# Expert-tile table built in two parts in a two-layer attention and mixture-of-experts kernel

### Which function is being tuned?

```python
x = x + L0_xattn(layernorm(x), ctx, hash_q, hash_k, ...)   # 16 heads of 8, hash mask
x = x + L0_ffn(layernorm(x), W_router, ...)                # top 2 of 8, relu(x @ W1[e] + b1) @ W2[e] + b2, width 512
x = x + L1_xattn(layernorm(x), ctx, ...)                   # 16 heads of 64, causal
x = x + L1_ffn(layernorm(x), W_gate, ...)                  # top 2 of 8, (silu(x @ Wg[e]) * (x @ Wu[e])) @ Wd[e], width 352
```

### What was edited?

Five of the 15 double tiles now come from a first table, made from the counts after the sixth batch (`first_table`); only whole pieces of 256 rows are taken for it. The other 10 doubles and 9 singles come from a second table after the last batch (`later_table`). In layer 0 the five tiles are woven into the last batch's program on every engine; in layer 1 they follow the last prefix sum on TensorE, ahead of the second table's wait. The clearing now covers 384 rows of each expert from the end after the seventh batch, all on SyncE's queue behind the first five tiles' loads, and the last batch's scatters wait for it. The expert buffers (`xt`, `ex`, `ht`, `sg`, `ye`) get their own memory, and the last batch uses other PSUM banks. `tile_up`, `tile_down`, `copy_x`, `relu`, `silu`, `gate`, `take_y` and `send_y` hold the old loop's bodies for one tile.

```diff
--- before.py
+++ after.py
 C1 = -(-F1 // P)
 FP1 = C1 * P
-ND, NS = 15, 9
+NA, NB_, NS = 5, 10, 9
+ND = NA + NB_
 NU = ND + NS
...
             for w in range(2):
                 sp.dma_start(stage[:, w, :], a["w1p"][:, w * 1024:(w + 1) * 1024]).then_inc(s[f"w1p_in{w}"], 16)
 
+            def tile(l, t, words):
+
+                k, n = t % 4, lanes(t)
+                if t >= 4:
+                    sp.wait_ge(*after(l, "e_x", t - 3))
+                    sp.wait_ge(*after(l, "e_dst", t - 3))
+                row = sp.value_load(tile_row[0:1, l, t:t + 1], min_val=0, max_val=ROWS - 2 * P)
+                src = xs[l][bass.ds(row, n * P), :].rearrange("(t p) d -> p t d", p=P)
+                sp.dma_start(xt[:, k, 0:n, :], src).then_inc(s[f"xe_in{k}"], 16)
+                if first_in_word(t):
+                    words.append(word_of(sp, l, t))
+                if t >= 4:
+                    sp.wait_ge(*after(l, "e_h", t - 3))
+                m = 2 * F1 if l else F0
+                src = a["wgu" if l else "w1"][:, bass.ds(expert(words[-1], t) * m, m)]
+                sp.dma_start(w_up[:, k, 0:m], src).then_inc(s[f"we_in{k}"], 16)
+
             def tiles(l):
 
+                words = []
+                sp.wait_ge(s["table_ready"], tables(l, 0))
+                for k in range(2):
+                    sp.wait_ge(*after(l, f"sent{k}", 16 * QT * TOPK * (B - 2) // 2))
+                for t in range(NA):
+                    tile(l, t, words)
                 sp.wait_ge(*after(l, "ends_ready", 1))
-                for e in range(E // 2):
-                    row = sp.value_load(ends_i[0:1, l, e:e + 1], min_val=e * REGION, max_val=e * REGION + T)
-                    sp.dma_start(xs[l][bass.ds(row, P), :], blank[:, :]).then_inc(s[f"slots_blank{l}"], 16)
-                sp.wait_ge(*after(l, "table_ready", 1))
-                word = []
-
-                def weights(t):
-
-                    if t % 4 == 0:
-                        word.append(word_of(sp, l, t))
-                    n = 2 * F1 if l else F0
-                    src = a["wgu" if l else "w1"][:, bass.ds(expert(word[-1], t) * n, n)]
-                    sp.dma_start(w_up[:, t % 4, 0:n], src).then_inc(s[f"we_in{t % 4}"], 16)
-
-                for t in range(4):
-                    weights(t)
-                sp.wait_ge(s[f"slots_blank{l}"], 16 * (2 + E))
-                sp.wait_ge(*after(l, "sent0", 16 * QT * TOPK * B // 2))
-                sp.wait_ge(*after(l, "sent1", 16 * QT * TOPK * B // 2))
-                for t in range(NU):
-                    k, n = t % 4, lanes(t)
-                    if t >= 4:
-                        sp.wait_ge(*after(l, "e_x", t - 3))
-                        sp.wait_ge(*after(l, "e_dst", t - 3))
-                    if l == 0 and t == 4:
+                for e in range(E):
+                    row = sp.value_load(ends_i[0:1, l, e:e + 1], min_val=e * REGION, max_val=e * REGION + T - S)
+                    dst = xs[l][bass.ds(row, 3 * P), :].rearrange("(t p) d -> p t d", p=P)
+                    sp.dma_start(dst, blank[:, None, :].broadcast_to([P, 3, PAY])).then_inc(s[f"slots_blank{l}"], 16)
+                sp.wait_ge(s["table_ready"], tables(l, NA))
+                for k in range(2):
+                    sp.wait_ge(*after(l, f"sent{k}", 16 * QT * TOPK * B // 2))
+                for t in range(NA, NU):
+                    if l == 0 and t == 11:
                         sp.wait_ge(s["wl_split"], 1)
                         sp.dma_start(stage[:, 0, :], a["w1p"][:, 2048:3072]).then_inc(s["w1p_in0"], 16)
-                    row = sp.value_load(tile_row[0:1, l, t:t + 1], min_val=0, max_val=ROWS - 2 * P)
-                    src = xs[l][bass.ds(row, n * P), :].rearrange("(t p) d -> p t d", p=P)
-                    sp.dma_start(xt[:, k, 0:n, :], src).then_inc(s[f"xe_in{k}"], 16)
-                    if t >= 4:
-                        sp.wait_ge(*after(l, "e_h", t - 3))
-                        weights(t)
+                    tile(l, t, words)
 
...
@@ -674,14 +702,103 @@
                 transpose_t2(0, d, (s["o_mul"], no(d) + 1))
 
                 scores0(b, 7)
+                tile_in(0, 0)
                 logits(0, d, None)
                 mix0(b, 3)
+                tile_in(0, 1)
+                tile_up(0, 0)
                 prefix(0, d, after(0, "idx_done", 2 * no(d) + 2))
-                untranspose0(b, 0)
-                transpose_t2(0, b, after(0, "hp_done", no(d) + 1))
+                untranspose0(b, 2)
+                tile_in(0, 2)
+                tile_up(0, 1)
+                pe.wait_ge(*after(0, "hp_done", no(d) + 1))
+                tile_down(0, 0)
+                transpose_t2(0, b, (s["o_mul"], no(b) + 1))
+                tile_in(0, 3)
+                tile_up(0, 2)
                 logits(0, b, None)
+                tile_down(0, 1)
                 prefix(0, b, after(0, "idx_done", 2 * no(b) + 2))
-
+                tile_in(0, 4)
+                tile_up(0, 3)
+                tile_down(0, 2)
+                tile_up(0, 4)
+                tile_down(0, 3)
+                tile_down(0, 4)
+
+            chosen = []
...
+            def tile_in(l, t):
+
+                if first_in_word(t):
+                    pe.wait_ge(s["table_ready"], tables(l, t))
+                    words.append(word_of(pe, l, t))
+                chosen.append(expert(words[-1], t))
+                pe.wait_ge(*after(l, f"xe_in{t % 4}", 16 * (t // 4 + 1)))
+                if t:
+                    pe.wait_ge(*after(l, "e_xt", t))
+                for k in range(lanes(t)):
+                    tr = pe.transpose(ps[:, 0, k * P:(k + 1) * P], xt[:, t % 4, k, 0:D], ident)
+                tr.then_inc(s["e_x"], 1)
+
...
+            def later_tiles(l):
+
+                tile_in(l, NA)
+                for t in range(NA + 1, NU + 2):
+                    if t < NU:
+                        tile_in(l, t)
+                    if t <= NU:
+                        tile_up(l, t - 1)
+                    if t >= NA + 2:
+                        tile_down(l, t - 2)
...
+            def first_tiles1():
+
+                pe.wait_ge(*after(1, "hp_done", B))
+                tile_in(1, 0)
+                tile_in(1, 1)
+                tile_up(1, 0)
+                for t in range(2, NA):
+                    tile_in(1, t)
+                    tile_up(1, t - 1)
+                    tile_down(1, t - 2)
+                tile_up(1, NA - 1)
+                tile_down(1, NA - 2)
+                tile_down(1, NA - 1)
+
             pipeline(prologue1, body1, epilogue1)
-            experts(1)
+            first_tiles1()
+            later_tiles(1)
 
...
@@ -1040,64 +1105,73 @@
                         take_out0(b, 0)
                     if r == 6:
                         t2_out(0, d)
+                copy_x(0, 0)
                 take_out0(b, 1)
+                copy_x(0, 1)
+                relu(0)
+                copy_x(0, 2)
+                relu(1)
                 t2_out(0, b)
+                copy_x(0, 3)
+                relu(2)
+                copy_x(0, 4)
+                relu(3)
+                relu(4)
+                weight_exp(0)
+
+            words, chosen = [], []
...
@@ -1331,7 +1412,11 @@
                 n = no(b)
                 if 0 in parts:
                     ve.wait_ge(*after(l, "pfx_psum", n + 1))
-                    pos = pfx_at(l)[:, 0:QT * E].rearrange("p (t e) -> p t e", t=QT)
+                    if n in (B - 3, B - 1):
+                        step(l, ve.tensor_tensor(cnt[:, :], totals(l, b), cst("region")[one, :], ALU.subtract))
+                    if n == B - 2:
+                        ve.tensor_copy(ends_i[:, l, :], totals(l, b)).then_inc(s["ends_ready"], 1)
+                    pos = pfx_at(l, b)[:, 0:QT * E].rearrange("p (t e) -> p t e", t=QT)
                     ve.tensor_tensor(hp[:, :, :, :], hot[:, :, :, :], pos[:, :, None, :].broadcast_to([P, QT, TOPK, E]),
                                      ALU.mult).then_inc(s["hp_done"], 1)
                 if 1 in parts:
...
+            def first_table(l, part):
+
+                n, order = NA, cst("order")[one, 0:NA, None].broadcast_to([1, NA, E])
+                if part == 0:
+                    step(l, ve.tensor_tensor(wholes[:, :, :], cnt[:, :, None].broadcast_to([1, E, 8]),
+                                             cst("wholes")[one, None, :].broadcast_to([1, E, 8]), ALU.is_ge))
+                    step(l, ve.tensor_reduce(dbl[:, :], wholes[:, :, :], AX, ALU.add))
+                    step(l, ve.tensor_tensor_scan(ends[:, 2, 1:E + 1], cst("one8")[one, :], dbl[:, :], 0.0, ALU.mult, ALU.add))
+                    step(l, ve.tensor_scalar(ends[:, 2, 1:E + 1], ends[:, 2, 1:E + 1], float(NA), None, ALU.min))
+                    step(l, ve.tensor_tensor(taken[:, 0, 0:E], ends[:, 2, 1:E + 1], ends[:, 2, 0:E], ALU.subtract))
```

(236 more changed lines are left out.)

328 lines of the change are left out of this document (101 added, 227 removed).

### Where does the old version spend its time?

One profiled execution on the slowest core, in us unless ns is written; L12 is line 12 of the kernel. 1 busy time (PEld: TensorE's weight loads), 2 busy tenths in 40 slices (PEclk: granted clock), 3 DMA queues, 4 the chain that ended last, 5 costly groups with the idle time before them and its releaser, 6 DMA issues.

```text
span 733.6 us, 15181 instructions
## 1 busy us (share of the span) xinstructions
PE 600.4 (82%) x4998; PEld 470.8 (64%) x4998; DVE 430.2 (59%) x1102; ACT 353.4 (48%) x945; POOL 342.8 (47%) x518
## 2 busy tenths in 40 slices
PE   1788888887429998699999999999999960999970
PEld 1555555554229997576878787868686640798970
DVE  6658999996443433366676767676757744233334
ACT  2147767765214333367665657575756520332320
POOL 7040555543524554234445656565655652145640
PEclk9999999998859999899999999999999995799995
DMA  9200000200054544410001000000000004255446
GB/s 253 85 8 9 16 22 24 80 16 24 29 159 122 141 125 120 142 44 1 23 1 31 9 30 9 9 9 9 8 9 9 13 18 138 78 151 153 130 128 172
DMA packets 42290, 46.86 MB, mean 64 GB/s; under 512 B 5678, under 2 KB 32820, under 8 KB 41942
## 3 DMA queue, kind: packets, MB, share of 16 engines
q1 hardware_dynamic: 34230, 35.22, 17.2%
q0 software_dynamic: 4544, 8.44, 3.3%
q10 hardware_dynamic: 3440, 2.23, 1.0%
HBM read 35.07 MB, written 11.71 MB: 64 GB/s over the span
## 4 chain that ended last, share of the span: by engine, by line
PE 65%; DVE 17%; issue 6%; DMA 5%; POOL 3%; SPq 2%; ACT 2%; POOLq 0%; DVEq 0%
PE ps L710 11%; PE ps L754 8%; PE ps L770 7%; PE ps L823 5%; PE ps L835 4%; PE ps L470 4%; DVE work L1264 4%; PE ps L848 4%; PE ps L784 3%; PE ps L498 3%; PE ps L810 3%; PE ps L808 3%; DMA work<-dispatch 2%; DVE ra L1256 2%; PE ps L532 2%
## 5 line engine op out<-in xcount | busy, mean ns | idle before, releaser
L1121 ACT ACTIVATE work<-ps,nb 128x128 f32<-128x128 f32 (+1 forms) x256 | 104.3, 420 | 29.8 <-DVE nb L1591 23.1
L1835 POOL DMA_INDIRECT results<-work,dsti x78 | 76.2, 977 | 90.9 <-DVE work L1553 37.6
L710 PE MATMUL ps<-work,w_up 128*128 128x256 f32 (+3 forms) x480 | 97.0, 351 | 0.0
L1852 POOL TENSOR_TENSOR work<-work,rc 128x256 f32<-128x256 f32 x64 | 39.3, 614 | 121.6 <-DVE rc L1599 121.5
L1264 DVE TENSOR_REDUCE work<-ps 128x4 f32<-128x1024 f32 x64 | 78.3, 1223 | 20.1 <-PE ps L504 18.4
L1774 POOL DMA_INDIRECT dispatch<-pay,sloti x64 | 65.6, 1025 | 38.1 <-DVE sloti L1340 21.8
L710 PEld LDWEIGHTS ps<-work,w_up 128*128 128x128 f32 (+1 forms) x480 | 77.6, 192 | 8.9
L980 ACT ACTIVATE work<-ps 128x1024 f32<-128x1024 f32 x64 | 65.5, 1024 | 28.1 <-PE ps L498 26.4
L1584 DVE TENSOR_REDUCE mx<-ps 128x6 f32<-128x768 f32 x64 | 60.9, 952 | 30.0 <-PE ps L810 29.9
L1606 DVE COPY work<-ps 128x768 f32<-128x768 f32 x64 | 61.1, 955 | 26.8 <-PE ps L823 26.6
L754 PE MATMUL ps<-w_dn,work 128*128 x546 | 70.6, 279 | 2.2 <-DVE work L1553 1.2
(11 more groups left out here) (162 smaller groups left out, 1190.7 us busy)
## 6 DMA issues: line engine op xcount, KB each, us to landing
w_up<-in_wgu SPq DMA_DIRECT2D x24, 352.0 KB, 3.4
w_up<-in_w SPq DMA_DIRECT2D x24, 256.0 KB, 3.1
work<-dispatch SPq DMA_DIRECT2D x30, 129.0 KB, 2.3
ct<-in_ctxT SPq DMA_DIRECT2D x16, 128.0 KB, 2.6
w_dn<-in_w SPq DMA_DIRECT2D x1, 2048.0 KB, 10.1
ybuf<-results SPq DMA_DIRECT2D x16, 128.0 KB, 2.3
work<-results SPq DMA_DIRECT2D x8, 256.0 KB, 5.0
stage<-in_w1p SPq DMA_DIRECT2D x3, 512.0 KB, 4.1
```

The costliest lines, as they stand in the source:

```text
L710: return pe.matmul(ps[0:f, bank, c0:c0 + n], w, ex[:, u % 2, 0:n], start=True, stop=True)
L1121: ac = act.activation(p1[:, pp % 2, e, cols], bk[:, cols], ACT.Exp, scale=SC1, bias=nb1[:, pp % 2, e, t:t + 1], accum_out=rs1[:, pp % 2, e ...
L1835: po.indirect_dma_start(yc[l], bass.IndirectOffsetOnAxis(ap=dsti[:, k, n:n + 1], axis=0), ye[:, k, n, :], None, bounds_check=TOPK * T - 1, ...
```

### What were the times without the change?

| | before |
|---|---|
| median of 3 runs, us | 730.68 (726.07 to 731.13) |
| profiled execution, its own time, us | 735.83 |
| its span, us | 733.6 |
| TensorE matmul busy, us (share) | 600.4 (82%) |
| VectorE busy, us (share) | 430.2 (59%) |
| ScalarE busy, us (share) | 353.4 (48%) |
| GpSimd busy, us (share) | 342.8 (47%) |
| share of the last-ending chain: TensorE, VectorE, DMA | 65%, 17%, 5% |

### Did it help?

Slower: a run takes 7.5% more time than it did.

The changed kernel takes 785.62 us (median of 10 runs), the kernel before 730.31 us on the same chip: a ratio of 1.075, with a 95% interval of 1.0704 to 1.0796. It is 55 us slower, where 717 us was forecast.

A forecast was written before the change was run, and what follows sets the result against it. It took the serial chain at both routings' ends, up to tile six, as the bound: 6 to 11 us gained in layer 0 plus 3 to 8 in layer 1, likeliest 13, giving 717 us, range 708 to 728.

The forecast's parts named there:

- these gaps: Ends of both routings, TensorE almost still during one serial chain: 15 us without tile work in layer 0, 609.4 to 626.4 in layer 1.
- Layer 0, six to eleven us gained up to the sixth tile: Layer 0's routing end: sixth tile's up projection starts near 223 to 228 us instead of 234.4, 6 to 11 us gained.
- The first tile's rows: Layer 0: first table follows batch seven's payload at 186 us, so the first tile's rows land near 194.
- Layer 1, three to eight us gained: Layer 1's routing end: sixth tile's up projection starts near 640 to 645 us instead of 648.3, 3 to 8 us gained.
- The delay: Layer 1: clearing queued only after the second up projection, so the last scatters land near 635 us.
- The way to the other side: TensorE's fixed order and tripled clearing make the sixth tile later in both layers: about 738 us; slower by over 1%: 0.10.

### Why was the prediction wrong?

**The main cause.** The change was forecast to save 13 us and cost 55. It takes five of a layer's 24 tiles from an early table, and with that it reordered GpSimd's loop over the tiles: after the scatters of tile u it copies the destinations of tile u+4, into the buffer that the scatter of tile u is still reading, and so it waits until that scatter has landed. The old loop copied for tile u+2 and waited for a scatter two tiles old. The new wait came 39 times and took 85.6 us. In layer 0 a double tile (256 rows) took about 5.5 us instead of 3.74, and the stretches from the sixth tile, the first of the later table, to the loads of the results grew by 26.7 us in layer 0 and 30.6 us in layer 1. With this order put alone into the kernel before, that kernel took 780.5 us (ratio 1.0687, 1.0635 to 1.0739). With the destination copies moved back to two tiles ahead and all else of the change kept, the changed kernel took 726.13 us; with eight destination buffers in place of four and the order kept, 720.85 us.

**The step that failed.** The prediction said that the change "puts five of 24 tiles into these gaps, and the chain to tile six then sets the end". It summed only up to the sixth tile's up projection and took the other 19 tiles to follow at their old pitch. That holds only while TensorE sets the pitch (the time from one tile to the next). In layer 0 of the kernel before, GpSimd stood idle for 1.28 us in a double tile of 3.74 us. In the new order its own work for a double tile takes 3.06 us from start to start (1.28 us from the first scatter to the second, 0.97 us for the second, 0.19 us for the copy and 0.62 us until the next scatter), which leaves 0.68 us of those 3.74 for waiting. The 39 waits for a landing took 1.28 to 4.17 us, 2.2 us in the mean, and so GpSimd, which was off the chain of waits, became the engine that sets the pitch. The loop's new order stood in the diff; the buffer's index, tile number modulo 4, and the distance of four tiles together gave the wait.

**Layer 0, six to eleven us gained up to the sixth tile: just under the low edge.** The sixth tile's up projection was forecast between 223 and 228 us and began at 224.07, but everything in that execution began some 4.6 us earlier, so that this agreement is luck. From the payload of batch seven it took 43.3 us, against 48.9 before, so 5.6 us were gained; in the kernel with eight destination buffers it was 5.9. The first tile's rows were forecast 8 us after that payload and were used 7.2 us after it.

**Layer 1, three to eight us gained: below the low edge, and hardly shown.** From the counts to the sixth tile's up projection it took 36.2 us, against 38.2 before, and 35.4 with eight buffers: 2.1 and 2.8 us. But the kernel before with the new loop order alone, which still has the one late table, took 36.4 us for the same stretch, most of the difference because its first up projection took 3.97 us, in a stretch with a granted clock of 0.75, and not 5.31 us at 0.56. Against that execution only 0.2 and 1.0 us are gained. The delay was seen in kind: the clearing comes late, and GpSimd waited 25.9 us for it before the last four scatters, which began at 657.41 us, and TensorE waited 4.88 and then 2.83 us for the next rows. Its terms were off: the clearing was taken to be queued behind the second up projection and in fact stands behind the first (it was issued from 643.06 us on, when the second was still running), and the last scatter landed 29 us after the counts where 25 were forecast. The wait stays in the other versions of the change (24.9 us with the copy moved back, 24.1 us with eight buffers); what the stretch would take without it was not tried.

**The way to the other side.** The prediction's strongest way to a slower kernel was TensorE's fixed order in layer 0 together with the clearing, at 738 us. The sign came out so, by another mechanism: both stretches that this story speaks of were no longer than before. The chance of 0.10 for slower by over 1% was given to the wrong story.

**What is left without the wait.** With eight buffers the kernel is 0.8% faster than the one before (ratio 0.992, 0.988 to 0.9959), some 6 to 8 us and not 13. In its trace the stretches to the sixth tiles are 5.9 and 2.8 us shorter and the tile stretches 4.7 and 1.3 us, while layer 1's attention is 2.7 us longer. The share of each of these in the 8 us was not tried separately. The first table's 16 small VectorE steps are not shown to be the cause of the longer attention: 2.5 us of it lie in the sixth batch, before any of these steps (38.67 us from the fifth batch's residual addition to the sixth's, against 36.18 before), and in the last batch, where some of them run, it took 30.0 us against 28.69 before, but also 30.05 us in the kernel before with the new loop order alone, which has none of them. In the changed kernel the attention stretch was 8.2 us longer, and 6.2 us of it lie in the last batch: from the seventh batch's residual addition to the eighth's took 34.92 us. There the 32 matmuls of the last output projection took 6.59 us against 3.81 before, at a granted clock of 0.61 in the stretch around it; why the clock was low in that execution stays open.

The Trainium skill, in "DMA: Bandwidth & Descriptors", section "Anatomy of one DMA — SWDGE (gpsimd) path", says that a transfer issued from GpSimd carries a fixed time of about 2 us, most of it the receipt of the write, whatever its size. The traces agree on the time for the shortest: the result scatters landed 2.1 us after their issue at the least, 2.9 us in the median and 5.5 us at the most in the changed kernel. They do not bear out where it goes: taken in order of issue, a scatter's first packet began 1.6 us after its issue in the median, so most of the 2.1 us had passed before any data moved. A loop that waits for its own scatter pays most of this once per tile.

### What carries over to other kernels?

When a loop is reordered, work out for every wait which earlier turn it now waits for: a ring of n buffers refilled n turns ahead, right behind the instruction that uses the buffer, is a ring of depth one. An engine that is off the chain has only its idle time within one pitch to spare (here 1.28 of 3.74 us), and a wait for a transfer's landing can be longer than that (here 1.28 to 4.17 us). A sum that ends where the changed part ends should say what sets the pace behind it, and check that engine's waits too.

### What did the runs show of the hardware?

The same 480 up-projection and 546 down-projection matmuls cost more TensorE time in the changed kernel, where they were held up: the up projections' busy time rose from 97.0 to 107.5 us and the down projections' from 70.6 to 81.6 us. Busy time of each engine in stretches of the kernel after (us, busy us and instructions of PE, PEld, DVE, ACT, POOL, granted clock, DMA share, GB/s):

```profile
710.00:720.00 10.00, 7.43 (x51) 6.15 (x50) 2.52 (x7) 1.69 (x5) 4.27 (x6) 1.00 0.36 102
720.00:730.00 10.00, 6.24 (x37) 5.28 (x36) 1.85 (x6) 1.65 (x6) 3.87 (x6) 0.79 0.37 104
730.00:740.00 10.00, 7.16 (x31) 6.58 (x32) 0.81 (x3) 1.10 (x4) 2.53 (x4) 0.50 0.36 100
```

After TensorE had stood idle for 2.57 us of the first of these stretches and 3.76 us of the second the granted clock fell from 1.00 (2.4 GHz) to 0.50 (1.2 GHz), and at 0.50 the engine was busy 7.16 of 10 us with 31 instructions, against 51 in 7.43 us at 1.00. So TensorE's busy share hides part of the stall. The busy time of GpSimd did not show it either: 342.8 us before, 343.4 after. The waits and the chain did.
